# Two-layer graph attention: first-layer probabilities transposed by TensorE and split from PSUM, the second layer's maximum taken in the exponential for all twelve heads, and a new order on every engine

**Profiler page.** The page is one execution under the profiler, slowest core; times in us unless marked ns, Lnnn a source line. Parts: engine busy times, 40 slices in busy tenths (PEclk is TensorE's granted clock), DMA queues, the critical chain, the costliest instruction groups (busy, mean ns, idle before and its releaser), DMA issues.

```text
span 1275.3 us, 31830 instructions
## 1 busy us (share of the span) xinstructions
PE 1045.2 (82%) x10186; PEld 838.4 (66%) x10186; DVE 1162.6 (91%) x1904; ACT 917.9 (72%) x1995; POOL 914.8 (72%) x717
## 2 busy tenths in 40 slices
PE   5489898988889888888988888898988889888650
PEld 4477676777677666767767776776777677677420
DVE  4768999999999999999999999999999999999873
ACT  4348887777788777778877777887777788777554
POOL 1146887777778777777877777887777778776765
PEclk9799998888998899889988889999888899888765
DMA  5146555645555565555545555555655555555543
GB/s 176 41 81 142 131 138 117 143 125 143 131 128 127 118 146 132 142 129 128 135 112 144 128 141 130 133 130 122 144 126 144 129 128 127 119 141 121 119 99 81
DMA packets 415537, 161.65 MB, mean 127 GB/s; under 512 B 369296, under 2 KB 410512, under 8 KB 415504
## 3 DMA queue, kind: packets, MB, share of 16 engines
q1 hardware_dynamic: 415504, 161.23, 53.0%
HBM read 30.56 MB, written 12.58 MB: 34 GB/s over the span
## 4 chain that ended last, share of the span: by engine, by line
DVE 45%; PE 28%; issue 20%; DVEq 2%; DMA 1%; POOL 1%; ACT 1%; SPq 1%; POOLq 0%; ACTq 0%
PE gen L511 11%; PE zp L600 7%; DVE sd_parts L1029 7%; DVE z_max L1185 6%; DVE sd L1011 4%; DVE z L1178 3%; DVE q_lo L982 3%; PE zp L650 3%; DVE k_lo L985 3%; PE gen L667 3%; PE zp L654 3%; DVE stats L1223 3%; DVE p_off L1115 2%; DVE p_part L1121 2%; DVE rstd L1235 2%
## 5 line engine op out<-in xcount | busy, mean ns | idle before, releaser
L1399 POOL TENSOR_TENSOR p_lo<-z,p_hi 128x1536 f16<-128x1536 f32 x64 | 200.0, 3126 | 23.4 <-ACT p_hi L848 23.4
L835 ACT ACTIVATE z<-z,z_off 128x128 f32<-128x128 f32 x512 | 156.5, 391 | 16.8 <-DVE z_off L1192 16.7
L617 PE MATMUL gen<-v_part,p0t 128*128 128x65 bf16 x1152 | 66.6, 195 | 75.1 <-DVE ctx_lo L1140 43.0
L617 PEld LDWEIGHTS gen<-v_part,p0t 128*128 128x128 f16 x1152 | 58.9, 98 | 92.7 <-DVE ctx_lo L1140 49.1
L1349 POOL TENSOR_TENSOR prod<-th,w_sd_rows 128x768 f32<-128x768 f32 x64 | 118.1, 1846 | 1.1 <-ACT th L757 1.0
L809 ACT ACTIVATE p<-p,p_off 128x128 f32<-128x128 f32 x384 | 118.6, 390 | 0.2 <-DVE p_off L1115 0.2
L1178 DVE SCALAR_TENSOR_TENSOR z<-zp,z 128x1536 f32<-128x1536 f32 x64 | 111.6, 1743 | 4.7 <-ACT z L818 4.7
L1185 DVE TENSOR_REDUCE z_max<-z 128x12 f32<-128x1536 f32 x64 | 111.4, 1741 | 0.0
L1381 POOL TENSOR_TENSOR rstd<-rstd,half_neg 128x2 f32<-128x2 f32 x32 | 22.4, 702 | 123.5 <-DVE rstd L1165 123.5
L749 ACT ACTIVATE x_part<-x 128x384 f16<-128x384 f32 x64 | 33.2, 519 | 102.8 <-DVE x L1173 102.8
L511 PE MATMUL gen<-Hw_hi,x1t 128*128 128x384 f16 x384 | 106.8, 334 | 0.0
(11 more groups left out here) (169 smaller groups left out, 4305.5 us busy)
## 6 DMA issues: line engine op xcount, KB each, us to landing
xt_raw<-x_t SPq DMA_DIRECT2D x32, 384.0 KB, 3.3
x_raw<-x SPq DMA_DIRECT2D x32, 384.0 KB, 3.3
x_held<-x SPq DMA_DIRECT2D x64, 192.0 KB, 2.7
x_kept<-x_held SPq DMA_DIRECT2D x64, 192.0 KB, 2.2
out<-out_tile SPq DMA_DIRECT2D x64, 192.0 KB, 1.9
mask_kept<-mask SPq DMA_DIRECT2D x32, 64.0 KB, 2.3
mask<-mask_kept SPq DMA_DIRECT2D x32, 64.0 KB, 1.9
adj<-adj SPq DMA_DIRECT2D x32, 32.0 KB, 2.0
```

The costliest lines, as they stand in the source:

```text
L617: pe.matmul(o, hi, v_part[i][:, g, head, :], start=(h == 0 and i == 0), stop=False, skip_group_check=True)
L835: last = act.activation(z[:, g, N * h:N * (h + 1)], z[:, g, N * h:N * (h + 1)], ACT.Exp, bias=z_off[:, g, h:h + 1])
L1399: pool.tensor_tensor(p1_lo[:, g, :], z[:, g, :], p1_hi[:, g, :], ALU.subtract).then_inc(w1_lo[g].sem, 1)
```

**Old kernel.**

| | before |
|---|---|
| median of three runs (lowest, highest) | 1277.76 us (1276.47, 1279.89) |
| profiled execution, its own time | 1277.08 us |
| its span | 1275.3 us |
| mean granted TensorE clock | 0.899 |
| VectorE busy | 1162.6 us (91%) |
| TensorE busy | 1045.2 us (82%) |
| ScalarE busy | 917.9 us (72%) |
| GpSimd busy | 914.8 us (72%) |
| DMA queue 1, packets' share of 16 engines | 53.0% |
| chain that ended last | DVE 45%, PE 28%, issue 20% |

**Reference program.**

```python
x = _layernorm(x + L0(x, adj))      # softmax(q k' / 8 + mask) v, 6 heads of 64, then Wf and bias
x = _layernorm(x + L1(x, adj))
def L1(x, adj):
    h = einsum('bnd,ade->bane', x, W)                   # 12 heads of 32
    th = tanh(h)
    attn = leaky(th @ w_src + swap(th @ w_dst), 0.2)
    attn = softmax(where(~adj, -999.0, attn))
    feat = elu(attn @ h + b)
    gate = sigmoid(x @ H_w.T + H_b)
    return gate * feat + (1.0 - gate) * x
```

**Modification.**

`p0_part` and the DMA transpose of it are gone. TensorE transposes the f32 `p0` into two `gen` banks for each graph (three heads each), ScalarE writes the scaled high part from PSUM to `p0t` and VectorE the low part from PSUM. GpSimd's `z_subtract` and the single exponential of four heads are gone; all twelve heads have their own exponential. The lists of steps, and the order and choice of the PSUM banks, are new on all engines.

```diff
-GEN_USERS = ("ctx0", "qk2", "ct0", "qk1", "ctx1", "pr0", "ct1", "qk0", "pr1", "sdt", "f0", "v0", "v1", "f1", "g1", "h0", "g0", "h1")
-ZP_USERS = ("sc0", "z0", "sc1", "z1")
+GEN_USERS = ("v0", "qk2", "qk1", "h0", "pr0", "ctx1", "h1", "qk0", "ct1", "v1", "f0", "pr1", "pt00", "pt01", "sdt", "g0", "f1", "ctx0", "g1", "ct0", "pt10", "pt11")
+ZP_USERS = ("z1", "sc0", "sc1", "z0")
...
-                def turn_weights0(g):
...
-                    sp.dma_start_transpose(p0t[:, g, :, :].rearrange("p i (a n) -> p (i a) n", a=H0),
-                                           p0_part[:, g, :, :].rearrange("p i n -> p (i n)"))\
-                        .then_inc(p0_turned[g].sem, 16)
...
+                def weights0_transposes(g, half):
+                    pe.wait_ge(sc_exp[g].sem, now(sc_exp[g]))
+                    bank_free(GEN_USERS, f"pt{g}{half}")
+                    for i in range(3):
+                        c = N * (3 * half + i)
+                        last = pe.transpose(bank(f"pt{g}{half}")[:, N * i:N * (i + 1)], p0[:, g, c:c + N], ident[:, :])
+                    last.then_inc(pt_mm[half][g].sem, 1)
...
                 def attend0(g):
...
-                        if h == 0:
-                            pe.wait_ge(p0_turned[g].sem, now(p0_turned[g]))
+                        if h % 3 == 0:
+                            pe.wait_ge(pt_lo[h // 3][g].sem, now(pt_lo[h // 3][g]))
...
-                def weights0_high(g):
...
-                    act.activation(p0_part[:, g, 0, :], p0[:, g, :], ACT.Copy, scale=PSCALE).then_inc(p0_high[g].sem, 1)
+                def weights0_high(g, half):
+                    act.wait_ge(pt_mm[half][g].sem, now(pt_mm[half][g]))
+                    act.wait_ge(ctx_mm[g].sem, prev(ctx_mm[g]))
+                    act.activation(p0t[:, g, 0, 3 * N * half:3 * N * (half + 1)], bank(f"pt{g}{half}")[:, 0:3 * N],
+                                   ACT.Copy, scale=PSCALE).then_inc(pt_hi[half][g].sem, 1)
...
                 def z_exponent(g):
                     act.wait_ge(z_offset[g].sem, now(z_offset[g]))
-                    for h in range(SUB_HEADS, H1):
+                    for h in range(H1):
...
-                def z_exponent_rest(g):
-                    act.wait_ge(z_sub[g].sem, now(z_sub[g]))
-                    act.activation(z[:, g, 0:SUB_HEADS * N], z[:, g, 0:SUB_HEADS * N], ACT.Exp).then_inc(z_exp[g].sem, 1)
...
-                def weights0_low(g):
...
-                    dve.scalar_tensor_tensor(out=p0_part[:, g, 1, :], in0=p0[:, g, :], scalar=PSCALE,
-                                             in1=p0_part[:, g, 0, :], op0=ALU.mult, op1=ALU.subtract)\
-                        .then_inc(p0_low[g].sem, 1)
+                def weights0_low(g, half):
+                    c = slice(3 * N * half, 3 * N * (half + 1))
+                    dve.wait_ge(pt_hi[half][g].sem, now(pt_hi[half][g]))
+                    dve.wait_ge(ctx_mm[g].sem, prev(ctx_mm[g]))
+                    dve.scalar_tensor_tensor(out=p0t[:, g, 1, c], in0=bank(f"pt{g}{half}")[:, 0:3 * N], scalar=PSCALE,
+                                             in1=p0t[:, g, 0, c], op0=ALU.mult, op1=ALU.subtract)\
+                        .then_inc(pt_lo[half][g].sem, 1)
...
-                def z_subtract(g):
-                    pool.wait_ge(z_offset[g].sem, now(z_offset[g]))
-                    zs = z[:, g, 0:SUB_HEADS * N].rearrange("p (a n) -> p a n", a=SUB_HEADS)
-                    pool.tensor_tensor(zs, zs, z_off[:, g, 0:SUB_HEADS].unsqueeze(2).to_broadcast([128, SUB_HEADS, N]), ALU.add)\
-                        .then_inc(z_sub[g].sem, 1)
```

The new list of GpSimd, whole, and that of VectorE around the small casts:

```diff
-                turn.later(1, z_subtract, 1)
                 turn.later(1, weights1_low, 0)
+                turn.late(1, source_target_products, 0)
+                turn.late(1, source_target_products, 1)
                 turn.step(0, mask0_bias)
                 turn.later(1, weights1_low, 1)
-                turn.late(0, deviation0)
-                turn.later(1, hidden_low, 1)
-                turn.late(1, hidden_low, 0)
-                turn.step(1, first_low, 0)
+                turn.step(0, value_part3, 0)
                 turn.late(2, features_difference, 0)
                 turn.late(2, gated_features, 0)
+                turn.step(-1, next_x_low)
+                turn.late(0, deviation0)
+                turn.late(2, features_difference, 1)
                 turn.late(2, mix, 0)
+                turn.late(2, gated_features, 1)
+                turn.step(1, first_low, 0)
+                turn.late(2, mix, 1)
+                turn.late(1, hidden_low, 0)
                 turn.step(1, first_low, 1)
-                turn.step(0, value_part3, 0)
-                turn.step(-1, next_x_low)
+                turn.late(1, hidden_low, 1)
                 turn.step(0, value_part3, 1)
-                turn.late(2, features_difference, 1)
-                turn.late(2, gated_features, 1)
-                turn.late(2, mix, 1)
-                turn.late(1, z_subtract, 0)
-                turn.step(1, source_target_products, 0)
                 turn.late(2, deviation1)
-                turn.step(1, source_target_products, 1)
...
+                turn.late(1, hidden_raised, 1)
+                turn.late(1, source_target_part1)
+                turn.late(2, features_norm, 0)
+                turn.step(0, value_residue, 1)
+                turn.late(1, source_target_residue)
+                turn.late(2, features_negative, 0)
+                turn.late(1, source_target_part2)
+                turn.late(1, source_target_part3)
```

More of the change, by code:

```diff
@@ L294, in two_layer_graph_attention @@
         v_done = [pair_of(f"v_done{i}", 0) for i in range(3)]
-        p0_high, p0_low = pair_of("p0_high", 0), pair_of("p0_low", 0)
-        p0_turned = [signal(f"p0_turned{g}", 0, DONE_BY_DMA) for g in range(2)]
+        pt_mm = [pair_of(f"pt_mm{k}", 0) for k in range(2)]
+        pt_hi = [pair_of(f"pt_hi{k}", 0) for k in range(2)]
+        pt_lo = [pair_of(f"pt_lo{k}", 0) for k in range(2)]
         ctx_mm, ctx_inv, ctx_ready = pair_of("ctx_mm", 0), pair_of("ctx_inv", 0), pair_of("ctx_ready", 0)
@@ L319, in two_layer_graph_attention @@
         z_copied, z_leaky = pair_of("z_copied", 1), pair_of("z_leaky", 1)
-        z_offset, z_exp1 = pair_of("z_offset", 1), pair_of("z_exp1", 1)
-        z_sub, z_exp = pair_of("z_sub", 1), pair_of("z_exp", 1)
+        z_offset, z_exp = pair_of("z_offset", 1), pair_of("z_exp", 1)
         w1_hi, w1_lo = pair_of("w1_hi", 1), pair_of("w1_lo", 1)
@@ L339, in two_layer_graph_attention @@
                             f"f{g}": f_norm[g], f"ct{g}": ct_lo[g]})
+            readers.update({f"pt{g}{half}": pt_lo[half][g] for half in range(2)})
         def bank(user):
@@ L476, in store @@
                     sp.dma_start(out_d[turn.pair(2), :, g, :], out_tile[:, g, :]).then_inc(stored[g].sem, 16)
+                turn.later(1, turn_weights1_high, 0)
                 turn.step(-1, load_transposed_x)
-                turn.later(1, turn_weights1_high, 0)
+                turn.later(1, turn_weights1_low, 0)
+                turn.later(1, turn_weights1_high, 1)
+                turn.later(1, keep_x1, 1)
+                turn.later(1, turn_weights1_low, 1)
+                turn.late(1, targets_flat)
                 turn.late(1, hold_x1, 1)
[L481 to L484, removed]
+                turn.late(-1, load_x)
                 turn.step(-1, load_adj0)
+                turn.step(1, copy_mask)
+                turn.late(1, keep_x1, 0)
                 turn.step(1, turn_x1, 0)
-                turn.late(-1, load_x)
-                turn.late(1, keep_x1, 0)
                 turn.step(1, turn_x1, 1)
-                turn.step(0, turn_weights0, 0)
+                turn.late(2, store, 0)
+                turn.late(2, store, 1)
                 turn.step(1, hold_x1, 0)
-                turn.step(1, copy_mask)
-                turn.step(0, turn_weights0, 1)
                 turn.step(0, keep_mask)
-                turn.late(2, store, 0)
-                turn.late(1, keep_x1, 1)
-                turn.late(2, store, 1)
             turns(sp, passed, body, other_loads)
@@ L671, in attend1 @@
                         last.then_inc(f_mm[g].sem, 1)
-                turn.late(0, attend0, 0)
+                turn.step(0, values, 0)
+                turn.later(1, attention1, 1)
                 turn.step(0, queries_keys, 2)
-                turn.late(0, context_transposes, 0)
                 turn.step(0, queries_keys, 1)
+                turn.late(1, hidden, 0)
+                turn.late(0, project, 0)
                 turn.late(0, attend0, 1)
-                turn.late(0, project, 0)
+                turn.late(1, hidden, 1)
+                turn.step(0, queries_keys, 0)
                 turn.late(0, context_transposes, 1)
-                turn.step(0, queries_keys, 0)
-                turn.late(0, project, 1)
-                turn.late(1, source_target_transposes)
+                turn.step(0, values, 1)
```

(139 more changed lines are left out.)

10 lines of the change are left out of this document (2 added, 8 removed).

**After the run.** New time over old: 0.9337, so faster.

| | before | after |
|---|---|---|
| median of four runs (lowest, highest) | 1278.83 us (1276.47, 1280.32) | 1193.92 us (1191.70, 1195.93) |
| ratio to before, 95% interval | 1 | 0.9337 [0.9314, 0.9361] |
| span of the profiled execution | 1275.3 us | 1192.4 us |
| mean granted TensorE clock | 0.899 | 0.95 |
| VectorE busy | 1162.6 us (91%) | 1046.7 us (88%) |

The account below looks back on a forecast made before the run. The prediction took VectorE's queue plus about 1.3 us of waits to bound each 37.45 us pair. Its terms, -0.4 - 0.7 + 0.5 = -0.6 us a pair, times 32 pairs, gave about -20 us: 1258 us, range 1215 to 1305.

Parts of the forecast that it names:

- VectorE was said to bound the kernel before: Kernel before: period of 37.45 us a pair is VectorE's queue, busy 36.1 us, plus about 1.3 us of waits.
- The low half of the probabilities, split from PSUM: First-layer probabilities on VectorE: two instructions, 2.63 us a pair, become four from PSUM, 2.2 us; 0.4 us saved.
- The small cast of `sd_parts`: VectorE's 48-element cast: 2,972 ns against 176 ns elsewhere, taken to wait for GpSimd's `p_lo` subtraction of 3,128 ns.
- A quarter of the cast's 2.8 us: Shared access of VectorE and GpSimd: 0.7 us a pair counted as won, the new order's effect being unreadable.
- The sum for VectorE: VectorE's two forecast savings a pair: 0.4 us from the low half, 0.7 us from the cast.
- the sum: Whole forecast for each pair: -0.4 - 0.7 + 0.5 = -0.6 us.
- TensorE was to go from 32.6 to 34.7 us: TensorE's busy time a pair with twelve added f32 transposes, leaving little slack.
- The transposes were charged 2.1 us: TensorE's twelve added f32 transposes at 0.17 us each, 2.1 us a pair.
- ScalarE was to stay off the path: ScalarE's added exponentials and copies: about 2.2 us on 28.6 a pair, staying below 31.
- 0.5 us were charged for the added crossings between the engines: Path crosses TensorE, ScalarE and VectorE once more for each half of the heads; 0.5 us a pair added.
- the rival that had the kernel slower: Added crossings stall TensorE's and VectorE's queues in turn by 1.5 us a pair, about 1300 us; slower given 0.33.

**Why the prediction had the direction and not the size.**

The change made the kernel faster by 6.6% (1278.8 to 1193.9 us). The prediction was 1258 us with a range from 1215 to 1305, so it had the direction, but the time lies outside the range.

The main cause of the measured gain is the new order of the engines' lists of steps. With TensorE's transposes in both and GpSimd's subtraction of four heads kept in both, the old order took 1264.0 us and the new one 1218.6: 45 of the 85 us. The transposes alone, in the old order, gave 15 us. Taking all twelve maxima in the exponential gave the last 25 us in the new order, but in the old order, alone, it cost 82 us.

What the order changes, as far as the traces show it, is how long VectorE stands still behind a GpSimd instruction. The time that VectorE's instructions lay above their own length was 6.2 us a pair before and 3.3 after. Two kernels that differ from these by the place of a few steps alone, and by no instruction, show what such stalls are worth. With `z_off`, a step of 12 elements for each partition, moved about 0.8 us earlier in the changed kernel and nothing else touched, its stall of 2.8 us went and the time fell from 1193.9 to 1163.9 us. With three small `sd_parts` steps of the kernel before (the split of the source and target sums) moved out of the way, and one step of TensorE's list with them, it took 1241.4 us, 3.0% less.

How much of the 45 us is stalls and how much is better-filled waits was not measured apart. Between those two kernels the time above own length falls by 1.2 us a pair, 38 us over 32 pairs, and VectorE's whole time by 1.8 us a turn, 58 us, so VectorE's time alone is enough for it. The length of the stalls does not give the time by itself: with the `sd_parts` steps moved about 1 us earlier it was 6.3 us a pair, as without the move, and the kernel took 1331.7 us, since the step that stood still now held up TensorE's projection.

Point by point:

- VectorE was said to bound the kernel before. The traces bear it out: it was busy, stalls included, for 35.7 us in turns of 36.4 to 37.5 us. Its busy time fell by 3.7 us a turn and the mean turn by 3.0, from 37.1 to 34.1 us.
- The low half of the probabilities, split from PSUM, was to save 0.4 us of VectorE's work. The number was right: four instructions of 540 ns, 2.16 us against 2.63, so 0.5. The reason was not. One of the two old instructions took 0.95 us and the other 1.71, as it stood still behind GpSimd's `xt_lo`; the work itself went from 1.9 to 2.2 us, and what was saved is that stall of 0.8 us.
- The small cast of `sd_parts`, 2,972 ns long, was taken to wait for GpSimd's long `p_lo`. That was right: it started 0.17 us behind `p_lo` and ended with it.
- A quarter of the cast's 2.8 us, 0.7 us, was counted as the whole worth of shared access: this is the step that failed. The cast lost its stall, but another small step, `z_off`, took one of nearly the same length (2.8 us), so these two cancel. The term counted one instruction and left out the others that stood still: the ELU step, `out_tile` and `rstd` were 2.3 us a pair above what they take in the changed kernel, and the total fell by 2.9 us, with a further 0.8 us in the old split of the probabilities. The sum for VectorE was -1.1 us a pair; it measured -3.7 (35.7 to 32.0).
- The direction is in part luck. Without the 0.7 us for the cast the sum would have been +0.1 us a pair, and that one stall was only exchanged for another; how the new order would meet the other long instructions was not worked out, and less GpSimd work in the old order made the kernel 82 us slower.
- TensorE was to go from 32.6 to 34.7 us and leave little slack: wrong. It measured 30.7 us in five turns of eight and 32.2 to 32.3 in three. The transposes were charged 2.1 us; added in the old order they raised TensorE's busy time by 0.6 to 0.7 us in turns of the same granted clock. And the time they were added to had some 6 us at a granted clock of 0.50 in it, which was no fixed property: it followed the 2 us for which TensorE stood behind the cast. In the changed kernel the clock fell in three turns of eight, which then took 35.0 to 35.2 us instead of 33.5.
- ScalarE was to stay off the path, below 31 us: its busy time is 29.2 us a turn of 33.5. That is busy time; whether its order costs something was not tried.
- 0.5 us were charged for the added crossings between the engines, and 1.5 us in the rival that had the kernel slower. VectorE's idle time rose by 0.7 us, from 1.4 to 2.1 us a turn, but not at the crossings: the new `p0t` steps have no idle time before them on VectorE. Most of it ended with ScalarE's `k_hi`, 26.5 us of 36 in 600. With the transposes alone, in the old order, TensorE waited 10.5 us in 600 for `p0t`, as long as it had waited for the DMA's `p0t` before.

The Trainium skill, page "TensorE: Matmul & The Clock Gate", section "Part 1: The HAM clock gate (the "warmup" mystery)", describes a gate with the two levels 1.2 and 2.4 GHz that follows how busy TensorE has been. The trace of the kernel before agrees: a granted clock of 1.00, then 0.28 us of work in 2 us, then 0.50. The changed kernel shows in addition that one and the same stall, 2.84 us of `z_off`, is followed by the drop in some turns and not in others.

**What to carry to other kernels.**

Where one shape of instruction has very different mean times in one profile, take the shortest as its work, add up what all the others lie above it, and look at the other engine's timeline for the long instruction that ends when they end; that sum, and not the busy share, says how much standing still a new order could take away. It does not give the time: 2.5 us of it taken away brought 0.9 us a pair here (1193.9 to 1163.9 us), and two kernels with 2.9 and 3.3 us took 1241.4 and 1193.9. A reordering is judged by where the long GpSimd instructions start against the steps of VectorE that were seen to stand still (steps with two SBUF inputs, casts and tensor-scalar steps), and here 0.1 us decided 3; taking work from GpSimd can make this worse. TensorE's busy time has to be split by granted clock before anything is added to it.

**What was not expected of the hardware.**

- A step of 48 elements for each partition took 3.07 us, 0.2 alone, where it started 0.08 us behind GpSimd's `p_lo`. In the changed kernel reductions and steps with a PSUM input took their usual time beside `p_lo`: the masking of the scores 0.96 us and the maximum behind it 0.89, against means of 0.95 and 0.92.
- Moving 2.2 us a pair from GpSimd to ScalarE's exponentials, in the old order, made the kernel 6.4% slower.
- With one unchanged stall in each turn, turns of the changed kernel have two lengths, 33.54 and 35.16 us, and the granted clock is 1.00 in the short ones and 0.95 in the long ones: a drop comes with 1.6 us.
